# Local attention stack: sums of squares laid out as rows, norms spread by a product, k moved in four transfers, steps reordered

### What does this kernel compute?

```python
def attn_layer(x, Wqkv, qs, ksc, Wo):          # 16 heads of 64
    q, k, v = (sh(t) for t in jnp.split(x @ Wqkv, 3, -1))
    q = l2norm(q) * qs                          # t / max(|t|, 1e-12), over the 64 features of a head
    k = l2norm(k) * ksc
    q = q * cos * scale + rotate_half(q) * sin * scale
    k = k * cos * inv + rotate_half(k) * sin * inv
    out = local_attention(q, k, v)              # windows of 32 tokens, each sees itself and the one before
    return out.transpose(0, 2, 1, 3).reshape(b, n, INNER) @ Wo

for i in range(6):
    x = attn_layer(shift_tokens(x), Wqkv[i], ...) + x
    x = ffn_layer(shift_tokens(x), ...) + x     # layer norm, 128 -> 2 x 341, gelu gate, -> 128
```

### What does the change do?

The sums of squares are now taken with a constant 128 x 8 matrix as weights and the squares as the moving side. Each group of 128 tokens is written to its own 32 partitions, so that the heads lie in rows and 128 tokens in columns; the norms, their seeds and their inverse roots are 128 wide in place of 32. ScalarE's repetition (`expand`) and the eight transposes give way to eight products with a constant 0/1 matrix, in two turns of four with a wait between them. The two tiles of scaled k become one, filled by four transfers of 128 KB. In steps 0 to 2 the order on TensorE becomes first half of q, sums of squares, k, second half of q; in step 3 the sums of squares come first. VectorE reads the norms ahead of the transposition in step 3 too, and the layer norm's scaling moves in between the maximum and the subtraction of the softmax. The output copy of step 3 moves ahead of the exponential on ScalarE. In the second full attention two positions in the order of work shift.

```diff
-        QK_STEP, ROWS_STEP = (4, 9) if rope is None else (4, 8)
+        QK_STEP, ROWS_STEP = (4, 9) if rope is None else (2, 10)
...
-        zeros = sb("zeros", [D, 2, NT * 2 * CH])
+        zeros = sb("zeros", [D, 2, D])
-        kbd = [sb(f"kbd{i}", [D, 2, KC]) for i in range(2)]
+        kbd = sb("kbd", [D, 2, 2, KC])
-        NSS = NT * 2 * CH
-        rnx = sb("rnx", [D, NSS, HALF])
+        NSS = D
+        spread8 = sb("spread8", [D, 2, 2, D])
...
-                        for i in range(2):
-                            for r in range(CH):
-                                q = slice(32 * r, 32 * r + 32)
-                                sp.dma_start(kbd[i][q, r % 2, WIN:KC], kn[q, i, :]).then_inc(S["kbd_full"], 16)
+                        for r in range(CH):
+                            q = slice(32 * r, 32 * r + 32)
+                            sp.dma_start(kbd[q, :, r % 2, WIN:KC], kn[q, :, :]).then_inc(S["kbd_full"], 16)
...
-                    def expand():
-
-                        act.wait_ge(S["rn_ready"], seen.next(S["rn_ready"]))
-                        nc.scalar.activation(rnx[:], rn[:, 0:NSS].unsqueeze(2).to_broadcast([D, NSS, HALF]), ACT.Copy)\
-                            .then_inc(S["rnx_ready"], 1)
...
-                    if c < 3 and has_ss:
+                    if has_ss:
                         read_norm()
...
-                    if has_var:
+
+                    def normed():
+
                         v.wait_ge(S["bc_ready"], seen.next(S["bc_ready"]))
...
                         nc.vector.tensor_reduce(out=smax[:], in_=sc, op=ALU.max, axis=AX.X).then_inc(S["step"], 1)
+                        if has_var:
+                            normed()
...
-                        for k in range(NT):
-                            for a in range(2):
-                                o = (k * 2 + a) * CH
-                                last = nc.tensor.matmul(R[3][:, 0, o:o + CH], sqs[a][:, 128 * k:128 * k + 128], block4[:],
-                                                        start=False, stop=True, skip_group_check=True)
+                        for a in range(2):
+                            for k in range(NT):
+                                last = nc.tensor.matmul(R[3][32 * k:32 * k + 2 * CH, 0, 0:D], block8[:, a, :], sqs[a][:, 128 * k:128 * k + 128],
+                                                        start=False, stop=(a == 1), skip_group_check=True)
...
+                    if c < 3:
+                        if b is not None:
+                            project_q(0)
+                        if has_ss:
+                            sums_of_squares()
+                        if b is not None:
+                            project_k()
+                            project_q(1)
+                    else:
+                        if has_ss:
+                            sums_of_squares()
+                        if prev is not None:
+                            read(1)
+                            output_products(2 * NC - 2, 2 * NC).then_inc(S["wo_ready"], 1)
...
-                        pe.wait_ge(S["kbd_full"], seen.next(S["kbd_full"], 2 * CH * 16))
+                        pe.wait_ge(S["kbd_full"], seen.next(S["kbd_full"], CH * 16))
...
+                    if has_ss:
+                        pe.wait_ge(S["rn_ready"], seen.next(S["rn_ready"]))
+                        claim(0, "r0_dve_b", "r0_dve_b")
+                        for turn in range(2):
+                            for k in range(2):
+                                for half in range(2):
+                                    rows, a, o = slice(64 * half, 64 * half + 64), (half + turn + 1) % 2, 256 * half + 128 * k
+                                    last = nc.tensor.matmul(R[0][:, 1 - a, o:o + 128], spread8[rows, a, k, :], rn[rows, 0:D], start=True, stop=True)
+                                    if turn == 0:
+                                        last.then_inc(S["b_turn"], 1)
+                            if turn == 0:
+                                pe.wait_ge(S["b_turn"], seen.next(S["b_turn"], 4))
+                        last.then_inc(S["b_ready"], 1)
...
-                    if has_ss:
-                        pe.wait_ge(S["rnx_ready"], seen.next(S["rnx_ready"]))
-                        claim(0, "r0_dve_b", "r0_dve_b")
-                        for a in (1, 0):
-                            for k in range(NT):
-                                o = (k * 2 + a) * CH
-                                last = nc.tensor.transpose(R[0][:, 1 - a, 128 * k:128 * k + 128],
-                                                           rnx[:, o:o + CH, :].rearrange("p h i -> p (h i)"), C["ident"][:])
-                        last.then_inc(S["b_ready"], 1)
```

More of the change, by code:

```diff
@@ L365, in unit @@
                     load_rows(1, 1 - par)
-                if m is not None and rope is not None:
-                    load_rows(0, par)
                 if s is not None:
@@ L375, in unit @@
                     load_heads(0, 1 - par)
-                if m is not None and rope is None:
+                if m is not None:
                     load_rows(0, par)
@@ L554, in maxima @@
                                             axis=AX.X, negate=True).then_inc(pair_dve[i], 1)
-                split_slots = (4, 5, 6, 7, 8) if rope is None else (6, 7, 7, 8, 9)
+                split_slots = (4, 5, 6, 7, 8) if rope is None else (5, 6, 7, 8, 9)
                 for n in range(H):
@@ L771, in _, with local_stack @@
             program(pe, unit, norms)
-def local_stack(nc, C, sem, previous, xs, x, x_kept, A, wqkv_first, qkvec_first, block4):
+def local_stack(nc, C, sem, previous, xs, x, x_kept, A, wqkv_first, qkvec_first, block8):
     with ExitStack() as ctx:
@@ L800, in local_stack @@
         qn, kn = sb("qn", [D, 2, T]), sb("kn", [D, 2, T])
-        kbd = [sb(f"kbd{i}", [D, 2, KC]) for i in range(2)]
[L802 to L805, removed]
+        kbd = sb("kbd", [D, 2, 2, KC])
+        ssq = sb("norm", [D, D + NT])
+        ntmp = sb("ntmp", [D, D + NT])
+        rn = sb("rn", [D, D + NT])
+        seed = sb("seed", [D, D + NT])
         seed_bias = sb("seed_bias", [D, 1])
-        NSS = NT * 2 * CH
-        rnx = sb("rnx", [D, NSS, HALF])
+        NSS = D
+        spread8 = sb("spread8", [D, 2, 2, D])
         p = sb("p", [D, NT * CH, 2 * WIN])
@@ L821, in local_stack @@
         hid = [fsq, xcn, sb("hid2", [D, T])]
-        names = ("late_pe late_act late_dve late_free wqkv_free qkvec_free consts_dve xc_ready q_dve q_act k_dve k_act v_act sq_free "
-                 "r2_act r0_dve r1_dve r3_dve rq_ready ra_ready sq_sum sq_ready ss_ready norm_read norm_ready seed_ready rn_ready var_ready normv_read normv_ready seedv_ready rnv_ready rnx_ready b_ready r0_dve_b "
+        names = ("late_pe late_act late_dve late_free wqkv_free qkvec_free consts_dve consts_pe xc_ready q_dve q_act k_dve k_act v_act sq_free "
+                 "r2_act r0_dve r1_dve r3_dve rq_ready ra_ready sq_sum sq_ready ss_ready norm_read norm_ready seed_ready rn_ready var_ready normv_read normv_ready seedv_ready rnv_ready b_turn sqk_ready centred_pe b_ready r0_dve_b "
                  "mask_placed r3_touched r3_cleared qn_ready kn_ready kbd_full s_ready t_ready p_ready rec_ready pn_ready pt_ready pt_ready_act pt_free pbd_free "
@@ L844, in loads @@
             sp.dma_start(tab[:], A["tab"]).then_inc(S["consts_dve"], 16)
+            sp.dma_start(spread8[:], A["spread8"]).then_inc(S["consts_pe"], 16)
             sp.dma_start(p[:].rearrange("p a b -> p (a b)"), A["mask"]).then_inc(S["mask_full"], 16)
@@ L857, in fills @@
             pool.wait_ge(S["filled"], done.next(S["filled"]))
-            for i in range(2):
-                nc.gpsimd.memset(kbd[i][:], 0.0).then_inc(S["filled"], 1)
-                pool.wait_ge(S["filled"], done.next(S["filled"]))
+            nc.gpsimd.memset(kbd[:], 0.0).then_inc(S["filled"], 1)
+            pool.wait_ge(S["filled"], done.next(S["filled"]))
             for i in range(2):
@@ L1038, in body, with seed_heads @@
                     has_ss, has_var = live(c, 1, b, prev), c == 3 and prev is not None
-                    if has_ss and c < 3:
+                    def seed_heads():
                         seeds(0, NSS, S["norm_ready"], S["seed_ready"])
@@ L1042, in body, with square_q, square_k @@
                             nc.scalar.activation(R[3][:, :, 0:NSS], zeros[:], ACT.Copy).then_inc(S["r3_cleared"], 1)
[L1043 to L1050, removed]
+                    def square_q(half):
+                        act.wait_ge(S["q_act"], seen.next(S["q_act"]))
+                        nc.scalar.activation(sq[0][:, half, :], R[0][:, half, :], ACT.Square).then_inc(S["q_dve"], 1)
+                    def square_k():
                         for half in range(2):
@@ L1054, in body @@
                         act.drain().then_inc(S["sq_ready"], 1)
-                    if has_var:
[L1056 to L1063, removed]
+                    if b is not None:
```

(91 more changed lines are left out.)

4 lines of the change are left out of this document (removed).

### What did one profiled run look like?

How to read it: one execution, slowest core, us unless ns; L and a number is a source line. 1 busy time by engine, 2 the same in 40 slices (tenths; PEclk the granted TensorE clock), 3 DMA queues, 4 the chain that set the end, 5 groups by cost and what they waited for, 6 DMA issues and landing times. The chain is left out here.

```text
span 4748.0 us, 116556 instructions
## 1 busy us (share of the span) xinstructions
PE 4426.3 (93%) x46020; PEld 2614.7 (55%) x46020; DVE 3530.1 (74%) x3768; ACT 2451.6 (52%) x3764; POOL 2477.3 (52%) x3513
## 2 busy tenths in 40 slices
PE   7999889999999999999999999999999998678898
PEld 3333366666666666666666666666666665322233
DVE  5777478777778778778778778778778776477774
ACT  1666545554555555555455555545555554135564
POOL 1111266666666666666566666666666665122213
PEclk6999989999999999999999999999999999779999
DMA  3222122222222222222222223222222222222220
GB/s 88 56 55 55 55 51 63 57 58 71 63 61 61 55 74 72 53 61 61 73 65 59 57 60 81 57 62 57 57 72 58 58 61 71 42 55 46 48 45 19
DMA packets 182135, 281.98 MB, mean 59 GB/s; under 512 B 58269, under 2 KB 80349, under 8 KB 175965
## 3 DMA queue, kind: packets, MB, share of 16 engines
q1 hardware_dynamic: 154300, 241.72, 21.4%
q10 hardware_dynamic: 27648, 37.79, 3.5%
HBM read 61.77 MB, written 17.56 MB: 17 GB/s over the span
## 5 line engine op out<-in xcount | busy, mean ns | idle before, releaser
L1144 DVE SCALAR_TENSOR_TENSOR x<-l_r,l_qkvec,l_tab 128x1024 f32<-128x1024 f32 x768 | 936.3, 1278 | 31.0 <-ACT l_sq L1047 27.9
L553 DVE TENSOR_REDUCE a_nmax<-a_pair 128x2 f32<-128x1024 f32 x512 | 609.4, 1220 | 223.4 <-PE a_pair L676 223.3
L453 ACT ACTIVATE a_pt<-a_st 128x512 f32<-128x512 f32 x1024 | 543.2, 603 | 281.6 <-PE a_st L660 276.3
L974 POOL TENSOR_TENSOR l_ntmp<-l_seed 128x32 f32<-128x32 f32 (+1 forms) x480 | 112.1, 234 | 777.9 <-ACT l_seed L1030 759.1
L1001 POOL TENSOR_TENSOR l_u<-x 128x512 f32<-128x512 f32 x384 | 491.4, 1280 | 0.0
L1002 POOL TENSOR_TENSOR l_u<-x 128x512 f32<-128x512 f32 x384 | 490.2, 1276 | 0.0
L1317 PE MATMUL l_r<-xs,l_wqkv 128*128 (+1 forms) x768 | 424.6, 660 | 38.8 <-DVEq L1224 38.8
L1406 PE MATMUL l_r<-l_pbd,l_va 128*64 128x160 f32 (+1 forms) x6144 | 441.2, 296 | 18.8 <-DMA l_pbd<-l_pt 18.7
L1007 POOL TENSOR_TENSOR l_p<-l_p,l_srec 128x1024 f32<-128x1024 f32 x192 | 365.4, 1903 | 175.3 <-DVE l_srec L1236 142.0
L1406 PEld LDWEIGHTS l_r<-l_pbd,l_va 128*64 128x64 f32 x6144 | 395.3, 137 | 80.1 <-issue 80.0
L1367 PE MATMUL l_r<-l_kbd,l_qn 64*32 64x128 f32 x24576 | 418.5, 279 | 12.2 <-DMA l_kbd<-l_kn 6.6
(11 more groups left out here) (204 smaller groups left out, 7452.7 us busy)
## 6 DMA issues: line engine op xcount, KB each, us to landing
l_kbd<-l_kn SPq DMA_DIRECT2D x1536, 64.0 KB, 2.0
l_pbd<-l_pt SPq DMA_DIRECT2D x768, 64.0 KB
l_pbd<-l_pt ACTq DMA_DIRECT2D x576, 64.0 KB
a_ks<-a_scr SPq DMA_DIRECT2D x96, 192.0 KB
a_qs<-a_scr SPq DMA_DIRECT2D x288, 64.0 KB
a_scr<-a_parts SPq DMA_DIRECT2D x48, 256.0 KB, 2.5
l_pbd<-l_pt SPq DMA_DIRECT2D x192, 56.0 KB
l_wqkv<-in_wqkv SPq DMA_DIRECT2D x6, 1536.0 KB, 6.5
```

The lines of the kernel that those rows point to most:

```text
L453: nc.scalar.activation(pt[n % 2][:, r, :], st[(4 * n + r + par) % 3][:], ACT.Exp, scale=SC).then_inc(exp_done, 1)
L553: nc.vector.tensor_reduce(out=nmax[:, n, 2 * i:2 * i + 2], in_=pair[i][:], op=ALU.max, axis=AX.X, negate=True).then_inc(pair_dve[i], 1)
L1144: last = nc.vector.scalar_tensor_tensor(out=t[a][:, 2 * half:2 * half + 2, :], in0=R[a][:, half, :].unsqueeze(1).to_broadcast([D, 2, T]), ...
```

### How long did it take before?

| what | value |
|---|---|
| median time of 3 runs | 4751.23 us (4747.26 to 4755.18) |
| profiled execution, its own time | 4749.81 us |
| its span | 4748.0 us |
| mean granted TensorE clock | 0.954 of full speed |
| TensorE products, busy | 4426.3 us (93%) |
| TensorE weight loads, busy | 2614.7 us (55%) |
| VectorE busy | 3530.1 us (74%) |
| ScalarE busy | 2451.6 us (52%) |
| GpSimd busy | 2477.3 us (52%) |

### What was expected?

TensorE was taken to bound the stack, VectorE and GpSimd its steps 0 and 1. Half the saving there and all in steps 2 and 3 gave 197 us; the forecast was 4751 - 190 = 4560 us, between 4450 and 4660.

### Did it help?

Run time went down by 3.2%.

The changed kernel takes 4599.14 us (median of 4 runs, 4594.33 to 4604.19) against 4749.24 us before: a ratio of 0.9681, 95% interval 0.9666 to 0.9696, or 150 us. The first fence is the same stretch of the stack as the earlier trace rows in the kernel after: length, then busy time of TensorE products, weight loads, VectorE, ScalarE and GpSimd, granted clock, DMA share and GB/s.

The account below looks back on a forecast made before the run.

Parts of the forecast that it names:

- TensorE sets the pace where it has the most to do: In the stack: TensorE, busy 1,938 of 2,000 us, sets the pace; steps 2 and 3 gain all of 1.37 us each.
- products into four separate column blocks run side by side: Sums of squares: 16 records over four column blocks overlap, taking 0.54 us a step instead of 1.91, saving 1.37 us.
- I expect the eight spreading products, in two turns, to cost about what the transposes cost: Spreading of the norms on TensorE: eight products cost about as much as the transposes they replace; no figure given.
- There I count half the saving: Steps 0 and 1, set by VectorE and GpSimd: only half of the 1.37 us saved a step is counted.
- The longer roots on GpSimd: Chain of the norms: 96 more columns add 1.65 us; GpSimd rises from 11.7 to about 13.3 us a step.
- The earlier sums in step 3: Step 3: earlier sums remove a VectorE stall, roughly paid for by wider norms and clearing; no separate size.
- the shorter issue of k keeps the scores from waiting: Transfers of k: issue falls from 4.94 us to about half, so the scores do not wait on it.

### Why was the prediction right in the total and wrong in three of its terms?

The forecast was 4560 us, between 4450 and 4660; measured were 4599 us, a gain of 150 us against the 190 us forecast.

The main cause of the measured outcome is a pair. TensorE got 3.7 us less to do in each of the 48 bodies of the stack, one for each layer and sequence (four steps of 0.92 us), and the new order of work let it go on where it would have waited. With the new sums in the old order the kernel took 4727 us, with the old sums in the new order 4737 us, with both 4599 us; all three have the four transfers of k. In the old order TensorE's busy time fell by 3.45 us a body (68.69 to 65.24) and the body stayed at 71.3 us: the rest, mostly waits, rose from 2.66 to 6.05 us. With both, busy time fell by 4.08 us, the rest rose by 1.29, and the body fell by 2.79.

Point by point, where a stretch runs from the softmax's subtraction of one step to that of the next:

- That TensorE sets the pace where it has the most to do was right for steps 2 and 3. Their two stretches fell from 23.43 to 21.62 and from 20.69 to 19.91 us, 2.59 us together, against 2 x 1.37 = 2.74 us forecast. That the two agree so well is luck: the sums of squares and the spreading of the norms saved only 2 x 0.92 = 1.84 us there, and with the new sums in the old order the two stretches together fell by 0.12 us. Some 0.5 us of the 2.59 came from TensorE's clock, which the prediction didn't count: the products of v and the scores, unchanged in their work, took 4.02 us a body in place of 4.52, with a lowered granted clock in 1 of the 48 stretches from step 2 to 3 in place of 14.
- That products into four separate column blocks run side by side was right. The sums of squares cost 0.63 us a step, against 0.54 us worked out from the score products and 1.91 us before; a record of 128 moving columns cost 39 ns, where the products of v on the whole array cost 119 ns for as many. The Trainium skill, in "TensorEngine Tiling (Array Packing)", section "Tiling Modes", lists 128 x 32 as a setting with four independent tiles; the trace agrees, with 16 records of 274 ns each within 0.62 us.
- "I expect the eight spreading products, in two turns, to cost about what the transposes cost" was a mis-sized term: 1.44 us a step against 1.08 us. In the trace each turn has 0.52 us of weight loads, and the second turn's loads wait 0.28 us for the end of the first. That takes 0.36 x 192 = 69 us of TensorE's saving.
- "There I count half the saving", for steps 0 and 1, was a mis-sized term, though VectorE and GpSimd were rightly named as what sets them. The two stretches gave 0.21 us and nothing (13.77 to 13.56, 13.46 to 13.47), 10 us in all against 66 us counted. A ring of softmax and rotation on VectorE, ScalarE and GpSimd, each waiting for the one before, already spaced most of them at 13.31 us. The wider clearing of the norms' place, 0.39 us in place of 0.23, made the ring 13.47 us, and fewer waits for the scores (30.6 us before, 3.3 us after) were all that the smaller work gave back. Taking the clearing out of the ring shortened just these stretches, to 13.41 and 13.25 us, though not the kernel (4610 us).
- The longer roots on GpSimd were sized well, 13.0 us a step against 13.3 forecast and 11.7 before, but weren't the brake in the new order: with the refinement of the heads' roots on 32 of 128 columns, the others left out, the kernel took 4596 us and the stretches stayed.
- The earlier sums in step 3 were put down as a small gain "roughly paid for by wider norms". That was the largest miss. With step 3 alone in its old order the kernel took 4682 us, 83 us more; with steps 0 to 2 alone in theirs 4642 us, 43 us more. In the old step 3 the heads' roots start only after the layer norm's mean, and the layer norm's own roots queue behind them on GpSimd; now wider, they make TensorE wait. Narrowing them in the old order gave back 45 us (4727 to 4682 us). The order of step 3 is several moves at once (the sums of squares ahead, the layer norm's spread behind that of the heads, the matching order on VectorE and ScalarE), and no run shows what each is worth.
- That the shorter issue of k keeps the scores from waiting was right: with eight transfers in place of four the kernel took 4641 us, 42 us more, and the scores waited for k.
- Not counted was the part behind the stack. From the last subtraction to the end it took 720 us before and 702 us after, and 693 to 706 us in the other kernels, all of which kept the second attention's new positions. No run isolated it.

The total came out near partly by luck. Steps 2 and 3 gave 2.59 x 48 = 124 us of the 131 us counted for them, but with the clock's help and not by the smaller work alone. Steps 0 and 1 gave 10 us of 66. The part behind the stack added some 18 us that weren't in the sum, and the stack's first subtraction came 6 us later.

### What carries over to other kernels?

When an engine that is busy for 97% of a stage gets less to do, ask at each of its waits whether the partner will be ready earlier too; without a new order, 3.45 us less work a body became 3.4 us more waiting here. Here the order that helped puts the long chain (sums, norm, roots) early and independent work between its ends. Test such a change as a pair: either half alone was worth at most 25 us of 150. Where the stretch between two instances of the same instruction stays the same in both traces, look for a ring of waits, and for what the change adds to it: here 0.16 us of clearing.

### What did the runs show of the hardware that was not expected?

The order of step 3 also decided how often the granted clock of TensorE fell. Of the 48 stretches from step 2 to step 3, 14 had a mean clock below 0.97 before the change and 1 after it. With step 3 in its old order and the new sums it was 11, alone or with the old order of the other steps, and 14 with narrow roots besides; with the old sums and the new order, and with steps 0 to 2 alone in their old order, it was 1. One such drop in the kernel before, by the busy times of two stretches (length, then busy time of TensorE products, weight loads, VectorE, ScalarE and GpSimd, granted clock, DMA share and GB/s). Up to 2057 us TensorE was busy without a gap at 1.00, with the sums of squares as its last work, followed by the variance:

```profile
2054.00:2057.00 3.00, 3.00 (x19) 2.15 (x18) 0.90 (x2) 1.38 (x3) 0.00 (x0) 1.00 0.00 0
2057.00:2062.00 5.00, 5.00 (x18) 3.97 (x17) 3.54 (x5) 1.53 (x3) 3.09 (x15) 0.53 0.17 39
```

At 0.53, near the 1.2 GHz level, the products of v took 3.76 us; in the same place of the kernel after they took 1.97 us. Averaged over the bodies, the products of v and the scores in this stretch took 2.27 and 2.25 us before and 2.00 and 2.02 us after, 0.5 us a body or some 25 us in all. What in the old step 3 makes the clock fall wasn't tried.

For k, SyncE's issue time went by the number of transfers and not by their bytes, between the two sizes tried: 4.94 us for eight of 64 KB, 2.57 us for four of 128 KB, about 0.62 to 0.64 us each.
